# A tiled attention and mixture-of-experts layer: an earlier load of the first expert weights, a second PSUM bank for the up product, and other ticks for routing, experts and sums

### Which function is being tuned?

```python
flat = layernorm(x).reshape(4096, 512)
scores = softmax(flat @ Wr + router_bias)            # 64 experts, top 4 of them
w, expert = top_k(scores, 4); w = w / w.sum(-1)
# each expert takes at most 128 (token, pick) pairs, in order of tokens
xb = rows of flat for each expert                     # 64 x 128 x 512
h = silu(xb @ Wg[e]) * (xb @ Wu[e])                   # 512 -> 128
out[token] += w * (h @ Wd[e])                         # scatter-add of rows
hs = silu(flat @ Sg[s]) * (flat @ Su[s])              # two shared experts, 512 -> 512
out += hs @ Sd[s]
result = x + layernorm(out)
```

### What does the change do?

SyncE issues the first four experts' weights at 12 instead of 2 ticks after the last group's place computation begins, and no longer waits for GpSimd to have cleared the row buffers. GpSimd clears them ahead of the last group's scatter. The up product alternates between banks 2 and 4; bank 4 is also the second bank of the down product, which brings two new waits on TensorE. Routing starts at tick 20 and comes every 35 ticks, the experts start at tick 326, and the sums start at tick 637 and come every 15 ticks.

```diff
--- before.py
+++ after.py
@@ -861,13 +861,13 @@
     SPAN = UNITS * TICKS
     LAST = NG - 1
     WEIGHTS_AT = [TICKS * u + 7 for u in (1, 2, 3)]
-    R0, R_EVERY = 2 * TICKS, 36
+    R0, R_EVERY = 20, 35
     r_at = [None] + [R0 + R_EVERY * (g - 1) for g in range(1, NG)]
     RESIDUAL, STATS, ROOT, NORM, TRANS, PARTS_AT, LOGITS, PICKS_AT, EXPS, PLACES = 0, 5, 8, 9, 16, 24, 26, 27, 32, 36
-    E0 = r_at[LAST] + PLACES + 54
+    E0 = r_at[LAST] + PLACES + 60
     e_at = [E0 + 9 * e // 2 for e in range(NE)]
-    C0 = e_at[-1] + 24
-    C_EVERY = 17
+    C0 = e_at[-1] + 28
+    C_EVERY = 15
     c_at = [C0 + C_EVERY * g for g in range(LAST)]
     END = NG * SPAN
 
@@ -965,7 +965,7 @@
         def beside_of(g):
             return beside[(g - EARLY_SUMS) % 2]
 
-        BANK_UP, BANK_D, BANK_T, BANK_ROUTE = 2, 3, 5, 7
+        BANK_UP, BANK_D, BANK_T, BANK_ROUTE = [2, 4], 3, 5, 7
         BANK_X, BANK_GU, BANK_Y = 5, 6, 7
         logit_ps = ps[:, BANK_ROUTE, 0:GT * NE].rearrange("p (t e) -> p t e", e=NE)
         place_ps = ps[:, BANK_ROUTE, GT * NE:2 * GT * NE].rearrange("p (t e) -> p t e", e=NE)
@@ -1094,13 +1094,12 @@
                     t = u - HC
                     sp.wait_ge(out_done, g * GT + t + 1)
                     sp.dma_start((acc_v if g < EARLY_SUMS else sh_v)[g, t], out[:, t % 2, :]).then_inc(stored[t % 2], DMA)
-                if k == r_at[LAST] + PLACES + 2:
+                if k == r_at[LAST] + PLACES + 12:
 
                     sp.wait_ge(x1_out, LAST * DMA)
                     sp.wait_ge(hT_out, LAST * DMA)
                     sp.wait_ge(partsT_ready, NG)
                     sp.wait_ge(route_ready, NG)
-                    sp.wait_ge(cleared, XG)
                     for e in range(SLOTS):
                         load_weights(e)
                 for e in expert_at(k, 5):
@@ -1114,7 +1113,7 @@
                     load_acc(1)
                     load_acc(2)
                 for c in range(AS, NG):
-                    if k == max(C0 + C_EVERY * (c - 1) + 3, SPAN * (c + 1) if c < LAST else 0):
+                    if k == max(C0 + C_EVERY * (c - 1) + 1, SPAN * (c + 1) if c < LAST else 0):
                         load_acc(c)
                 if g == LAST and u > HC and j == TICKS - 1:
                     store_last(u - HC - 1)
@@ -1161,12 +1160,13 @@
                 if (u, j) == (HC, 0):
                     load_hT(g + 1)
                 for r in group_at(k, PLACES + 5):
+                    if r == LAST:
+                        pool.wait_ge(h2_out, LAST * DMA)
+                        pool.wait_ge(hT_psum, NG * GT)
+                        for s in range(XG):
+                            pool.memset(xg[s], 0.0).then_inc(cleared, 1)
                     scatter(r)
 
-            pool.wait_ge(h2_out, LAST * DMA)
-            pool.wait_ge(hT_psum, NG * GT)
-            for s in range(XG):
-                pool.memset(xg[s], 0.0).then_inc(cleared, 1)
             pool.wait_ge(scattered, NG * PICKS * DMA)
             pool.dma_start(tok_tab[:].rearrange("p e b -> p (e b)"), tok_dram.rearrange("(c e) b -> c (e b)", c=CAP)
                            ).then_inc(table, DMA)
@@ -1252,14 +1252,16 @@
                 up, kc = divmod(j, KC)
                 s, at = divmod(hc * P, HS)
                 f = slice(at, at + P)
-                bank = BANK_UP if up else hc % 2
+                bank = BANK_UP[hc % 2] if up else hc % 2
                 w_hi, w_lo = gu_parts[2 * s + up]
                 if g and hc == 0 and j == 0:
                     pe.wait_ge(hT_in, g * DMA)
                 if g == 0 and hc == LATE and j == 0:
                     pe.wait_ge(raw_lo, 1)
-                if kc == 0 and n >= (1 if up else 2):
-                    pe.wait_ge(prod_done, n if up else n - 1)
+                if kc == 0 and n >= 2:
+                    pe.wait_ge(prod_done, n - 1)
+                if j == KC and hc == 1 and g:
+                    pe.wait_ge(out_done, g * GT)
                 last = mm3(pe, ps[:, bank, :], w_hi[:, kc, f], w_lo[:, kc, f], hT[:, 0, kc, :], hT[:, 1, kc, :],
                            kc == 0, kc == KC - 1)
                 if kc == KC - 1:
@@ -1271,6 +1273,8 @@
                     pe.wait_ge(raw_lo, len(PARTS))
                 if hc == 0 and g < LAST and n >= 2:
                     pe.wait_ge(out_done, n - 1)
+                if hc == 0 and t == 1:
+                    pe.wait_ge(prod_done, (g + 1) * HC)
                 if hc == 0 and g == LAST and t < 2:
                     pe.wait_ge(out_done, LAST * GT)
                 if hc == 0 and g == LAST and t == 2:
@@ -1504,7 +1508,7 @@
                 n = g * HC + hc
                 dve.wait_ge(gu_ready, 2 * n + 2)
                 dve.wait_ge(silu_done, n + 1)
-                dve.tensor_tensor(prod[:, hc % 2, :], ps[:, BANK_UP, :], silu[:, hc % 2, :], ALU.mult
+                dve.tensor_tensor(prod[:, hc % 2, :], ps[:, BANK_UP[hc % 2], :], silu[:, hc % 2, :], ALU.mult
                                   ).then_inc(prod_done, 1)
                 dve.wait_ge(a_hi_done, n + 1)
                 dve.tensor_tensor(aT_lo[:, hc, :], prod[:, hc % 2, :], aT_hi[:, hc, :].bitcast(F32), ALU.subtract
```

### What does the profiler show before the change?

One profiled execution on the slowest core, in us unless ns is written; L12 is line 12 of the kernel. 1 busy time (PEld: TensorE's weight loads), 2 busy tenths in 40 slices (PEclk: granted clock), 3 DMA queues, 4 the chain that ended last, 5 costly groups with the idle time before them and its releaser, 6 DMA issues. The chain is left out here.

```text
span 1836.3 us, 26542 instructions
## 1 busy us (share of the span) xinstructions
PE 1641.5 (89%) x8992; PEld 1113.4 (61%) x8992; DVE 919.3 (50%) x2064; ACT 828.3 (45%) x1008; POOL 551.7 (30%) x813
## 2 busy tenths in 40 slices
PE   5989999799997999979958989894999999999887
PEld 4753357533574335743336777773888888887665
DVE  5865339753497535954546776650212212212345
ACT  2557745677455774567733242321222222222343
POOL 0004420044100441016414354353334434433100
PEclk8989999999998999989978999997999999999999
DMA  6010000200002000022133657433698887785595
GB/s 229 1 47 1 0 1 1 92 1 0 2 1 92 1 0 1 12 81 69 46 141 134 243 176 274 171 137 110 171 259 212 207 258 195 205 264 113 162 274 126
DMA packets 97309, 206.96 MB, mean 113 GB/s; under 512 B 13248, under 2 KB 13376, under 8 KB 95409
## 3 DMA queue, kind: packets, MB, share of 16 engines
q1 hardware_dynamic: 74032, 152.29, 24.1%
q0 software_dynamic: 23168, 53.22, 13.5%
HBM read 130.25 MB, written 77.79 MB: 113 GB/s over the span
## 5 line engine op out<-in xcount | busy, mean ns | idle before, releaser
L333 POOL TENSOR_TENSOR probs<-probs,tri 128x128 f32<-128x128 f32 x512 | 228.7, 471 | 696.7 <-ACT probs L510 694.8
L510 ACT ACTIVATE probs<-ps_att,tau_sb 128x1024 f32<-128x1024 f32 (+1 forms) x320 | 339.0, 1116 | 118.5 <-PE ps_att L420 117.9
L445 PE MATMUL ps_att<-probs,v_now 128*33 128x512 f32 (+3 forms) x1536 | 284.9, 500 | 0.5
L69 PE MATMUL ps_ffn<-hT_now,weights 128*128 128x512 f32 x384 | 173.2, 451 | 37.8 <-DVE prod_sh L1507 36.3
L750 DVE COPY sums<-ps_att 33x512 f32<-33x512 f32 x128 | 87.9, 687 | 236.2 <-PE ps_att L445 234.2
L420 PE MATMUL ps_att<-qT,kT 128*128 (+4 forms) x768 | 167.9, 340 | 29.8 <-ACT probs L510 24.7
L1142 POOL DMA_INDIRECT tok<-pair,cell x128 | 132.4, 1034 | 157.6 <-DVE cell L1564 121.0
L445 PEld LDWEIGHTS ps_att<-probs,v_now 128*33 128x33 f32 x1536 | 77.3, 112 | 156.7 <-issue 128.3
L69 PE MATMUL ps_att<-weights,hT_hi 128*128 128x512 f32 x384 | 164.4, 428 | 8.3 <-issue 6.1
L1185 POOL DMA_INDIRECT acc<-y,tok_tab x64 | 101.5, 1586 | 211.7 <-DMA acc<-y,tok_tab 164.5
L420 PEld LDWEIGHTS ps_att<-qT,kT 128*128 (+1 forms) x768 | 62.7, 99 | 163.5 <-issue 105.4
(11 more groups left out here) (184 smaller groups left out, 2881.1 us busy)
## 6 DMA issues: line engine op xcount, KB each, us to landing
w_gu<-in_L_ffn_Wg SPq DMA_DIRECT2D x64, 256.0 KB, 3.0
w_gu<-in_L_ffn_Wu SPq DMA_DIRECT2D x64, 256.0 KB, 3.5
w_d<-in_L_ffn_Wd SPq DMA_DIRECT2D x64, 256.0 KB, 4.8
hT<-hT_route SPq DMA_DIRECT2D x7, 2048.0 KB, 7.5
hT_now<-hT POOLq DMA_DIRECT2D x7, 2048.0 KB, 11.9
xb<-in_L_attn_x SPq DMA_DIRECT2D x4, 2048.0 KB, 8.6
norm<-att SPq DMA_DIRECT2D x16, 512.0 KB, 2.8
h_sh<-norm SPq DMA_DIRECT2D x8, 1024.0 KB, 7.5
```

The lines of the kernel that those rows point to most:

```text
L69: pe.matmul(out, l_hi, r_hi, start=first, stop=False, skip_group_check=True)
L333: last = pool.tensor_tensor(block_at, block_at, tri[:], ALU.mult)
L445: last = pe.matmul(ps[s * ODD:s * ODD + VW, BANK_SUM + f, col:col + n * P], v_now[:, slot, s, kb, :], probs[:, (2 * g + s) % GROUPS, at:at ...
L510: act.activation(probs[:, i % GROUPS, 0:width], ps[:, (i % 2) * GB:(i % 2 + 1) * GB, :].rearrange("p a b -> p (a b)")[:, 0:width], ACT.Exp ...
```

### How fast was the old version?

| what | before |
|---|---|
| time, median of 3 (lowest to highest) | 1830.09 us (1827.70 to 1831.56) |
| time of the profiled execution, its span | 1838.34 us, 1836.3 us |
| busy share of the span: PE, DVE, ACT, POOL | 89%, 50%, 45%, 30% |
| mean granted TensorE clock | 0.95 of full |
| shared-expert block in the profile | from about 950 us to the end |
| 1740 to 1760 us (sums): DMA share, rate | 1.06, 325 GB/s |
| 1780 to 1800 us (sums): DMA share, rate | 0.88, 239 GB/s |
| expert weight loads | 3 x 64, 256 KB each |

### What was predicted before the run?

TensorE was taken to set the pace, so its removed idle time counts: 24.6 + 2.3 + 18 + 2 - 2 = 45 us, 1830 - 45 = 1785 us, with 1772 to 1802 us holding it 8 times in 10.

### What happened to the run time?

Run time went down by 1.0%.

| | before | after |
|---|---|---|
| time, median of 4 | 1830.82 us | 1814.51 us |
| lowest to highest | 1827.70 to 1838.21 us | 1807.60 to 1820.83 us |
| ratio, 95% interval | | 0.9898 (0.987 to 0.9926) |
| span of the profiled execution | 1836.3 us | 1819.1 us |
| busy share PE, DVE, ACT, POOL | 89%, 50%, 45%, 30% | 90%, 51%, 45%, 30% |

What follows compares the result with a forecast made beforehand.

Steps and rivals of the forecast that it cites:

- The stall: TensorE's 24.64 us wait behind the weight loads and output stores: gone, minus 24.6 us, and minus 2.3 us of half clock.
- Room at the experts' start: GpSimd's scatter, table and gathers end near 1262 us; tick 326 would come about then or a little later.
- The second up bank, 18 us and 2 us of clock: TensorE's 13 other product waits, 35.5 us: 4 ticks more per half save 18 us, plus 2 us of clock.
- Routing ticks, counted as nothing: Routing's new first tick and spacing: the prediction's sum has no term for them.
- Sums, 2 us lost to fuller queues: At the sums, 15 ticks each instead of 17 press on nearly full DMA queues: 2 us taken off the gain.
- The 6.3 us wait at the first sum: Longest of TensorE's 13 other product waits: the later start of the sums loosens it; no separate size given.

### Why was the prediction too high in its gain?

The forecast was 1785 us, 45 us less than before. Measured were 1814.51 us, 16.3 us less, ratio 0.9898 (0.987 to 0.9926). The main cause of the gain is one removed stall, worth 25.2 us by itself. The 20 us forecast for a second PSUM bank of the up product never came (1.1 us more time with it than without), and new routing ticks, forecast at nothing, took 8.2 us back.

**The stall: right.** Forecast were 24.6 us of wait and 2.3 us of slow clock behind it, 26.9 us. SyncE held its program for GpSimd's clearing of the row buffers, the output stores stood behind that, ScalarE behind the stores, TensorE behind ScalarE. With the early load alone, all else as before, the kernel took 1807.95 us against 1833.11 us, ratio 0.9846 (0.9805 to 0.9888), a gain of 25.2 us; of the 768 ticks of the program's schedule (three matmuls of the shared experts each) the 32 with the stall shrank by 27.6 us, and the 288 ahead of them, the routing stage, by 0.2 us. The Trainium skill says in "PSUM — Partial Sum Buffer", section "Engine vs sequencer instructions", that the queues of ScalarE, VectorE and GpSimdE are strict first in, first out. The traces agree: ScalarE's silu, which needed no store, waited behind a copy that stood 34.27 us for one.

**Room at the experts' start: right.** GpSimd's gathers for the first experts went out from 1260.15 us in the kernel after, and TensorE reached the first expert at 1271.2 us with no wait for rows or weights.

**The second up bank, 18 us and 2 us of clock: wrong, and the step that failed.** It took the 35.5 us of TensorE's shorter waits for VectorE's product for slack that half a unit (4 ticks) more would cover, and some half of it for gain. They were waits for an engine that was late anyway. With the second bank added to the early load the kernel took 1809.07 us, 1.1 us more than without it; the waits for the product fell from 33.4 to 7.9 us, those for the layernorm's output rose from 2.8 to 18.9 us and those for the low part of the product from 3.1 to 18.8 us. All of these come from the same engine in the same order. In the routing stage that engine was at work (17.0 of 18.0 us of the product waits with one bank), so TensorE, once ahead, met it at the next thing that it needed: the routing stage took 276.9 us with one bank and 276.5 us with two. Beside the experts TensorE did win 8.3 us with the bank from tick 322 to tick 640, in the profiled executions, and lost them at the first sum: VectorE stood idle there for 13.32 us, for loads that can't go out before the last of the 64 scatter-adds has landed, and that one came no earlier with the bank (the loads went out 424.0 us after tick 322, and 422.4 us without it). Taking the bank out of the whole change gave a ratio of 0.9895 (0.9846 to 0.9944), the same as with it (0.9898).

**Routing ticks, counted as nothing: wrong.** Starting routing at tick 20 and spacing it by 35, on top of the early load and the second bank, made 1809.07 us into 1817.28 us, 8.2 us more, and the ticks of the routing stage 10.6 us longer. I looked at the room behind the last group's table, and not at what stands ahead of each piece in VectorE's program. Moved by 4 ticks, the picks of the first routed group (the choice of its top 4 experts) had their logits 3.1 us later and came behind a product, for which VectorE idled 5.15 us and which cost them 2.8 us more. The scatter and the load of activations behind it started 6 us later, and TensorE waited for that load (3.39 us instead of 0.99) and for VectorE's low part of a product (3.71 instead of 0.91). Either half of this change by itself (every 35 from tick 16, ratio 0.9852; every 36 from tick 20, ratio 0.987) costs nothing that shows against 0.9864 without any, but in the second of these, as profiled, the routing stage was 3.3 us longer and the stage behind it 12.6 us shorter, which no run explains. Why the two halves together cost more than either stays open.

**Sums, 2 us lost to fuller queues: about nothing came of it.** The whole change with experts and sums at their old ticks has a ratio of 0.9905 (0.9872 to 0.9938), against 0.9898 with the new ones. The 6.3 us wait at the first sum, which I took to loosen, became one of 10.87 us. VectorE waits there for the first loads of sums, and GpSimd now issues the 2 MB of the last group's activations 2.2 us ahead of them, since the store of the first sum, which stood one tick ahead of that load in GpSimd's program and now stands seven behind it, no longer holds it back. The kernel after, GpSimd, SyncE, VectorE and TensorE:

```profile
1688.56 1.55 POOL L1185 DMA_INDIRECT acc<-y,tok_tab  x1 [3.78 <-DMA acc<-y,tok_tab]
1691.18 0.61 POOL L1148 DMA_DIRECT2D hT_now<-hT  x1 [1.08 <-PE ps_ffn L71]
1693.37 2.63 SPq L1053 DMA_DIRECT2D acc<-acc  x3
1704.39 0.69 DVE L1511 TENSOR_TENSOR prod_sh<-ps_ffn,silu_sh 128x512 f32<-128x512 f32 x1 [16.84 <-DMA acc<-acc]
...
1706.51 0.79 PE L69 MATMUL ps_ffn<-d_hi,aT_hi 128*128 128x512 f32 x1 [10.87 <-DVE aT_lo L1514]
```

From the issue of the loads to VectorE's next work pass 11.0 us. In the kernel before, where that other load was issued behind them, these were 5.7 us:

```profile
1713.35 1.48 SPq L1053 DMA_DIRECT2D acc<-acc  x3
...
1719.05 0.69 DVE L1507 TENSOR_TENSOR prod_sh<-ps_ffn,silu_sh 128x512 f32<-128x512 f32 x1 [11.60 <-DMA acc<-acc]
```

They go with the order of the two. With the whole change but the experts' and the sums' old ticks, which puts the other load behind again, they were 5.6 us:

```profile
1691.76 1.48 SPq L1053 DMA_DIRECT2D acc<-acc  x3
...
1697.34 0.69 DVE L1511 TENSOR_TENSOR prod_sh<-ps_ffn,silu_sh 128x512 f32<-128x512 f32 x1 [13.36 <-DMA acc<-acc]
```

So it is in all seven kernels in which VectorE waited for these loads: 5.4 to 5.8 us in five with the other load behind, 11.0 and 10.5 us in two with it ahead. Yet this cost the kernel nothing that shows: TensorE's waits at the first sum came to 10.9 us in the kernel with the old ticks too.

The sum as measured: 25.2 us from the load, minus 1.1 for the bank, minus 8.2 for the routing ticks, plus about 1 for the new ticks of experts and sums (0.9905 - 0.9898 = 0.0007 of 1830 us) is 17 us, against 16.3 us measured. Each term is a difference of two medians whose executions spread by 3 to 14 us, so it is good to a few us, and the close agreement is in part luck.

### What carries over to other kernels?

A long wait of the busiest engine can be worth its full length when everything behind it has room, as here; follow it through the in-order programs to the one semaphore that holds them, and free that alone. A wait for an engine that is itself late, through its own work or through a transfer, was not won by one more buffer here: add up all waits for that engine before and after, not the one line, and look for the next point at which a transfer holds everyone. On a fixed schedule of ticks, before moving a piece, look at what then stands ahead of it in each engine's program.

### What did the runs show that I had not expected?

- The smaller change is at least as good: the early load alone has a ratio of 0.9846 (0.9805 to 0.9888), the whole change 0.9898 (0.987 to 0.9926).
- The end of the scatter-adds fixes when the last stage begins. In the five kernels in which VectorE waits for the first sum's loads and the load of activations is issued behind them, tick 647 begins 11.3 us after VectorE's first work behind that wait, whatever TensorE had won before.
- The scatter-adds of the 64 experts form a chain in which each waits for the one before. From the first to the last issue they took 411.3 us before (1297.46 to 1708.76) and 409.2 us after (1279.35 to 1688.56), 6.5 us each, with TensorE busy for 99 of 100 us beside them. TensorE's own pace is nearly the same, 141.1 us from tick 400 to tick 500 in both kernels, which is 6.35 us for the 4.5 ticks of an expert; by the last expert the scatter-add was issued 11.7 us behind its tick before and 14.2 us after.
- A wait costs more than its length: in the kernel after, the 20 us window in which the 10.87 us wait ends has a mean granted clock of 0.71, the next 20 us, without a wait, 1.00. Windows of the kernel after (us; busy us and instructions of PE, of its weight loads, of DVE, ACT and POOL; granted clock, DMA share, GB/s):

```profile
1700.00:1720.00 20.00, 13.49 (x49) 10.97 (x50) 11.99 (x40) 8.93 (x14) 1.35 (x1) 0.71 0.61 185
1720.00:1740.00 20.00, 20.00 (x89) 16.54 (x89) 6.63 (x14) 7.40 (x12) 2.56 (x2) 1.00 1.09 288
```
